# Four graph layers in one kernel: node arrays moved as 112 and 13 partitions, two score spreads placed beside the scans, source nodes of the sorted edges on GpSimd

## The diff under test

Every move of a node array with 125 partitions (load of `x`, the stores of `h_table`, `xt_table`, `hh_table` and `out`) becomes two transfers, of partitions 0 to 111 and 112 to 124. The 19 pairs of operations for the source nodes go from VectorE, where they stood before layer 2's product, to GpSimd, after layer 1's sums; the operations before and after them on VectorE move ahead of layer 1's statistics. In layer 3 ScalarE selects groups 0 and 1 of the next chunk before it waits for the exponents of the current one, and TensorE spreads them before it waits for the exponentials, no longer between the first sums.

```diff
+        SPREAD = ((0, 112), (112, WN))
+        def moved_in_two(eng, out_, in_, signal):
+            for lo, hi in SPREAD:
+                eng.dma_start(out_[lo:hi], in_[lo:hi]).then_inc(signal, 16)
...
-            sp.dma_start(h_table.rearrange("(w p) d -> p w d", p=WN), h[:]).then_inc(s_table, 16)
+            moved_in_two(sp, h_table.rearrange("(w p) d -> p w d", p=WN), h, s_table)
...
(gpsimd, before the gathers of layer 2)
+            pool.wait_ge(s_src_lane, 1)
+            for w in range(1, NW):
+                pool.drain()
+                nc.gpsimd.tensor_scalar(past, position, offset[:, w:w + 1], float(WN), ALU.is_ge, ALU.mult)
+                pool.drain()
+                last = nc.gpsimd.tensor_tensor(src_nodes, src_nodes, past, ALU.add)
+            last.then_inc(s_src_f, 1)
...
(scalar, attention)
                     words.load(c + 1, 1 - p)
+                    for b in range(2):
+                        select_and_load(c + 1, b, 1 - p)
                     act.wait_ge(s_argc, c + 1)
                     nc.scalar.activation(run, top, ACT.Exp).then_inc(s_expc, 1)
...
                     if not tail:
-                        for b in range(CHUNK):
-                            select(b, words.of(1 - p, b), c + 2)
-                            act.wait_ge(s_sel, visits.now())
-                            load_dst(CHUNK * c + 2 * CHUNK + b, b)
+                        for b in range(2, CHUNK):
+                            select_and_load(c + 1, b, 1 - p)
                         scores(c + 1, i + p, 1 - p)
...
(tensor, attention)
                     words.load(c + 1, 1 - p)
+                    pe.wait_ge(s_lrelu, c + 1)
+                    for k in range(2):
+                        spread_s_dst(k, words.of(1 - p, k))
                     pe.wait_ge(s_expc, c + 1)
...
-                    pe.wait_ge(s_lrelu, c + 1)
-                    for b, spread in enumerate(((0, 1), (2, 3), (4,), (), ())):
+                    for b, spread in enumerate(((2,), (3,), (4,), (), ())):
                         sum_group(c, p, b)
...
(vector, before layer 2's product)
-            dve.wait_ge(s_posi, 1)
-            dve.drain()
-            for w in range(1, NW):
-                V.tensor_scalar(low, place, offset[:, w:w + 1], float(WN), ALU.is_ge, ALU.mult)
-                dve.drain()
-                V.tensor_tensor(flat(src_f[:]), flat(src_f[:]), low, ALU.add)
-                dve.drain()
             staged_and_taken(stage_h(2), take2)
...
+            dve.wait_ge(s_src_f, 1)
             sums(2, D, rel_idx, lambda i, b: None)
```

More of the change, by code:

```diff
@@ L60, in gnn_kernel @@
         start_table = nc.dram_tensor("start_table", (NG + CHUNK, GE + 1), F32, kind="Internal").ap()
-        dst_table = nc.dram_tensor("dst_table", (NG + CHUNK, GE), F32, kind="Internal").ap()
+        dst_table = nc.dram_tensor("dst_table", (NG + 2 * CHUNK, GE), F32, kind="Internal").ap()
         tile_table = nc.dram_tensor("tile_table", (2, NG, GT), F32, kind="Internal").ap()
@@ L254, in gnn_kernel @@
         s_share, s_prefix, s_digits, s_digits_t, s_moves = (sem(n) for n in ("shares_ready", "shares_summed", "digits_ready", "digits_turned", "moves_ready"))
-        s_lane, s_turn, s_turned, s_perm, s_posi = sem("lanes_ready"), sem("turns_ready"), sem("edges_turned"), sem("permuted_out"), sem("positions_ready")
+        s_lane, s_turn, s_turned, s_perm, s_src_lane, s_src_f = sem("lanes_ready"), sem("turns_ready"), sem("edges_turned"), sem("permuted_out"), sem("src_lanes_ready"), sem("src_nodes_ready")
         s_begun = sem("gathers_begun")
@@ L389, in _ @@
                 sp.dma_start(raw[:, i, :], a[n].rearrange("(g e) -> g e", e=GE)).then_inc(s_edges, 16)
-            sp.dma_start(x[:], a["x"].rearrange("(w p) d -> p w d", p=WN)).then_inc(s_x, 16)
+            moved_in_two(sp, x, a["x"].rearrange("(w p) d -> p w d", p=WN), s_x)
             tiles_w = tile_table.rearrange("t g j -> g t j")
@@ L401, in _ @@
             sp.dma_start(dst_table[0:NG, :], flt[:, 0, :]).then_inc(s_dst_t, 16)
-            sp.dma_start(dst_table[NG:NG + CHUNK, :], flt[0:CHUNK, 0, :]).then_inc(s_dst_t, 16)
+            sp.dma_start(dst_table[NG:NG + 2 * CHUNK, :], flt[0:2 * CHUNK, 0, :]).then_inc(s_dst_t, 16)
             sp.wait_ge(s_flt, 2)
@@ L455, in store_xt @@
                 sp.wait_ge(s_ev, EV_BASE[2] + R // 2 * (2 * i + b + 1))
-                sp.dma_start(xt_h[bass.ds(2 * i + b, 1), :, :].rearrange("w p c -> (w p) c"),
-                             xt_out[:, b, :]).then_inc(s_xt[b], 16)
+                moved_in_two(sp, xt_h[bass.ds(2 * i + b, 1), :, :].rearrange("w p c -> (w p) c"), xt_out[:, b, :], s_xt[b])
             pairs(sp, store_xt)
@@ L465, in store_hh @@
                 sp.wait_ge(s_ev, EV_BASE[3] + 2 * i + b + 1)
-                sp.dma_start(hh_h[bass.ds(2 * i + b, 1), :, :].rearrange("w p d -> (w p) d"),
-                             hh_out[:, b, :]).then_inc(s_hh[b], 16)
+                moved_in_two(sp, hh_h[bass.ds(2 * i + b, 1), :, :].rearrange("w p d -> (w p) d"), hh_out[:, b, :], s_hh[b])
             pairs(sp, store_hh)
             sp.wait_ge(s_x_new[3], 1)
-            sp.dma_start(out.rearrange("(w p) d -> p w d", p=WN), x[:]).then_inc(s_out, 16)
-            sp.wait_ge(s_out, 16)
+            moved_in_two(sp, out.rearrange("(w p) d -> p w d", p=WN), x, s_out)
+            sp.wait_ge(s_out, 32)
         @block.gpsimd
@@ L557, in _ @@
             nc.gpsimd.memset(acc[:], 0.0).then_inc(s_zero[1], 1)
-            gathers(1, h_table, D, [(s_table, 16)])
+            gathers(1, h_table, D, [(s_table, 32)])
             pool.wait_ge(s_perm, 1)
-            nc.gpsimd.iota(moves[:, 2, :, :].rearrange("p g j -> p (g j)"), [[TE, NG * GT]], base=0, channel_multiplier=1,
-                           allow_small_or_imprecise_dtypes=True).then_inc(s_posi, 1)
+            past, _, position, _ = (moves[:, k, :, :].rearrange("p g j -> p (g j)") for k in range(4))
+            src_nodes = src_f[:].rearrange("p g j -> p (g j)")
+            nc.gpsimd.iota(position, [[TE, NG * GT]], base=0, channel_multiplier=1, allow_small_or_imprecise_dtypes=True)
             pool.wait_ge(s_nb, NB_BASE[1] + NW)
             nc.gpsimd.memset(acc[:], 0.0).then_inc(s_zero[2], 1)
-            gathers(2, xt_table, D, [(s_xt[b], 16 * NW // 2) for b in range(2)])
+            pool.wait_ge(s_src_lane, 1)
[5 more added lines that the diff above has]
+            last.then_inc(s_src_f, 1)
+            gathers(2, xt_table, D, [(s_xt[b], 32 * NW // 2) for b in range(2)])
             pool.wait_ge(s_x_new[2], 1)
@@ L568, in _ @@
             for b in range(2):
-                pool.wait_ge(s_hh[b], 16 * NW // 2)
+                pool.wait_ge(s_hh[b], 32 * NW // 2)
             def gather_att(c, i, p, tail):
@@ L768, in scores, with select_and_load @@
                     load_penalties(c + 1)
+                def select_and_load(c, b, p):
+                    select(b, words.of(p, b), c + 1)
+                    act.wait_ge(s_sel, visits.now())
+                    load_dst(CHUNK * c + CHUNK + b, b)
                 words = Words(act)
@@ L777, in attention_sorted @@
                 for b in range(CHUNK):
-                    select(b, words.of(0, b), 1)
-                    act.wait_ge(s_sel, visits.now())
-                    load_dst(CHUNK + b, b)
+                    select_and_load(0, b, 0)
                 scores(0, 0, 0)
@@ L1273, in _ @@
             V.tensor_copy(span_f[:, 2:3], span_f[:, 2:3]).then_inc(s_flt, 1)
-            dve.wait_ge(s_x, 16)
+            dve.wait_ge(s_x, 32)
             with dve.Fori(0, NW) as w:
@@ L1550, in _ @@
             pairs(dve, stage1)
+            low, high, place, spare2 = (flat(moves[:, k, :, :]) for k in range(4))
+            V.tensor_copy(ints(spare2), high)
+            dve.drain()
+            V.tensor_single_scalar(ints(high), ints(spare2), 15, ALU.bitwise_and)
+            V.tensor_single_scalar(ints(spare2), ints(spare2), 4, ALU.arith_shift_right)
+            dve.drain()
+            V.scalar_tensor_tensor(flat(rel_idx[:, 0:NG, :]), ints(high), 2048.0, low, ALU.mult, ALU.add)
+            V.tensor_copy(flat(src_f[:]), ints(spare2)).then_inc(s_src_lane, 1)
+            for q in range(2):
+                V.tensor_copy(span_f[:, q:q + 1], place_of_group[:, q:q + 1])
+            dve.drain()
+            span(offset[0:NG, 1:NW])
+            V.tensor_copy(span_f[:, 0:1], span_f[:, 0:1]).then_inc(s_flt, 1)
             with dve.Fori(0, NC) as c:
@@ L1653, in take2 @@
                 if not first:
-                    dve.wait_ge(s_xt[b], 16 * i)
+                    dve.wait_ge(s_xt[b], 32 * i)
                 for q in range(R // 2):
@@ L1658, in take2 @@
                     V.tensor_copy(xt_out[:, b, 2 * D * q:2 * D * q + 2 * D], bank[2 + q][0:WN, :]).then_inc(s_ev, 1)
-            low, high, place, spare2 = (flat(moves[:, k, :, :]) for k in range(4))
-            V.tensor_copy(ints(spare2), high)
-            dve.drain()
```

(15 more changed lines are left out.)

## The program it belongs to

```python
h = jnp.maximum(_layernorm(x), 0.0)
x = x + _L0_gnn_ref(h, edge_index, ...)                     # mean over incoming edges, two products
h = jnp.maximum(_layernorm(x), 0.0)
x = x + _L1_gnn_ref(h, edge_index, edge_attr_256, ...)      # sum of relu(h[src] + edge_attr), MLP 256-512-256
h = jnp.maximum(_layernorm(x), 0.0)
x = x + _L2_gnn_ref(h, edge_index, edge_type_8, ...)        # xt = h @ weight[r]; sum at row=src of xt[type, dst]
h = jnp.maximum(_layernorm(x), 0.0)
x = x + _L3_gnn_ref(h, edge_index, ...)                     # attention over incoming edges

# _L3_gnn_ref, 8 heads of 32
hh = (x @ W).reshape(n, H, D)
s_src = jnp.einsum('nhd,hd->nh', hh, a_src)
s_dst = jnp.einsum('nhd,hd->nh', hh, a_dst)
scores = jax.nn.leaky_relu(s_src[src] + s_dst[dst], negative_slope=0.2)
m = jax.ops.segment_max(scores, dst, num_segments=n)
e = jnp.exp(scores - m[dst])
alpha = e / jax.ops.segment_sum(e, dst, num_segments=n)[dst]
out = jax.ops.segment_sum(hh[src] * alpha[:, :, None], dst, num_segments=n)
# then + x, layernorm, elu
```

## Baseline

| what | value |
| --- | --- |
| median of three runs | 4241.68 us |
| profiled execution, its own time | 4239.37 us |
| its span | 4237.4 us |
| busy: TensorE / VectorE / GpSimd / ScalarE | 66% / 56% / 49% / 24% |
| layer 2's product, 2022 to 2200 us: share of the 16 DMA engines, rate | 0.29, 118 GB/s |
| GpSimd idle before its first gather of layer 2 | 334.75 us |
| VectorE idle for `x` to land, at 32.24 us | 3.94 us |
| store of `out_x` issued at | 4214.25 us |
| attention, 3200 to 4130 us: busy TensorE / VectorE / GpSimd / ScalarE | 618.66 / 553.51 / 535.63 / 263.60 us |

### Its profile

The page is one execution under the profiler, slowest core; times in us unless marked ns, Lnnn a source line. Parts: engine busy times, 40 slices in busy tenths (PEclk is TensorE's granted clock), DMA queues, the critical chain, the costliest instruction groups (busy, mean ns, idle before and its releaser), DMA issues.

```text
span 4237.4 us, 60694 instructions
## 1 busy us (share of the span) xinstructions
PE 2799.9 (66%) x10665; PEld 1814.2 (43%) x10666; DVE 2363.7 (56%) x5547; ACT 1005.1 (24%) x2233; POOL 2094.6 (49%) x2048
## 2 busy tenths in 40 slices
PE   3567888667777777774866666666446766676651
PEld 1235555545555555542334444444224443443441
DVE  6986686567776666645422222222436665655566
ACT  1000111145555555443000000000122333232210
POOL 0640070077777666600027777777157776555510
PEclk9768888889999899986987777777668887878785
DMA  2000000065555555500233333333046555454420
GB/s 69 0 0 0 0 0 0 16 198 186 181 184 170 158 159 162 155 4 20 105 117 105 105 105 105 105 105 105 26 128 158 147 144 134 117 130 107 116 60 24
DMA packets 214465, 414.27 MB, mean 98 GB/s; under 512 B 39056, under 2 KB 133402, under 8 KB 211808
## 3 DMA queue, kind: packets, MB, share of 16 engines
q0 software_dynamic: 90000, 248.44, 21.5%
q1 hardware_dynamic: 103588, 119.59, 8.7%
q10 hardware_dynamic: 20720, 44.83, 3.1%
HBM read 383.52 MB, written 29.20 MB: 97 GB/s over the span
## 4 chain that ended last, share of the span: by engine, by line
PE 33%; issue 17%; DVE 15%; POOL 14%; DVEq 9%; ACT 6%; DMA 3%; ACTq 1%; POOLq 0%; SPq 0%
POOL stage L551 13%; PE psum L979 6%; PE psum L1131 6%; PE psum L885 4%; PE psum L920 3%; PE psum L1052 3%; PE psum L909 3%; PE psum L1117 3%; DVE stage L1412 2%; ACT hT L655 2%; ACT hT L656 2%; DVE stage L1410 2%; POOL stage L577 1%; DVE hT L1533 1%; DVEq L1410 1%
## 5 line engine op out<-in xcount | busy, mean ns | idle before, releaser
L551 POOL DMA_INDIRECT stage<-xt_table,slot x625 | 591.0, 946 | 524.8 <-issue 522.4
L577 POOL DMA_INDIRECT stage<-hh_table,slot x625 | 607.1, 971 | 460.6 <-issue 281.6
L551 POOL DMA_INDIRECT stage<-h_table,slot x625 | 677.4, 1084 | 308.9 <-issue 214.6
L885 PE MATMUL psum<-stage,onehot 128*125 128x256 f32 x1710 | 495.3, 446 | 231.4 <-DMA stage<-xt_table,slot 124.8
L979 PE MATMUL psum<-hT 128*128 128x313 f16 x2500 | 412.9, 326 | 212.5 <-ACT hT L656 212.5
L1365 DVE TENSOR_TENSOR acc<-acc,psum 125x256 f32 x290 | 122.1, 421 | 701.2 <-PE psum L885 675.8
L885 PEld LDWEIGHTS psum<-stage,onehot 128*125 128x125 f32 x1710 | 365.4, 221 | 342.2 <-issue 149.1
L1410 DVE TENSOR_SCALAR stage<-hT,block_base,moves 128x500 f16 x776 | 357.7, 461 | 154.0 <-issue 79.8
L885 PE MATMUL psum<-stage,nodesT_b 128*125 128x256 f32 x1170 | 338.1, 445 | 124.6 <-DMA stage<-xt_table,slot 91.9
L979 PEld LDWEIGHTS psum<-hT 128*128 128x128 f16 x2500 | 256.8, 106 | 372.4 <-ACT hT L656 253.0
L909 PE MATMUL psum<-stage 128*125 x776 | 302.0, 504 | 171.0 <-DVE stage L1412 154.9
(11 more groups left out here) (316 smaller groups left out, 3871.1 us busy)
## 6 DMA issues: line engine op xcount, KB each, us to landing
stage<-in_edge_attr SPq DMA_DIRECT2D x125, 640.0 KB
hT<-dst_table ACTq DMA_DIRECT2D x130, 312.5 KB
xt_table<-hT SPq DMA_DIRECT2D x20, 1000.0 KB
stage<-h_table,slot POOLq DMA_INDIRECT x625
stage<-xt_table,slot POOLq DMA_INDIRECT x625, 2.7
stage<-hh_table,slot POOLq DMA_INDIRECT x625
nodes_b<-start_table ACTq DMA_DIRECT2D x130, 20.0 KB
hh_table<-hh_out SPq DMA_DIRECT2D x20, 128.9 KB
```

The costliest lines, as they stand in the source:

```text
L551: pool.indirect_dma_start(rows[:, b, j, 0:width], None, table, bass.IndirectOffsetOnAxis(ap=slot[:, b, j:j + 1], axis=0)).then_inc(s_rows[ ...
L577: pool.indirect_dma_start(rows_att[:, CHUNK * p + b, j, :], None, hh_table, bass.IndirectOffsetOnAxis(ap=slot[:, CHUNK * p + b, j:j + 1], ...
L885: last = nc.tensor.matmul(bank[6 + b % 2][0:WN, 0:width], onehot[b % 2][:, j, 0:WN], rows[:, b, j, 0:width], start=(j == 0), stop=(j == GT ...
```

## Measured

New time over old: 0.9722, so faster.

The changed kernel takes 4126.86 us (median of eight runs, 4116.8 to 4136.13) against 4244.72 us in the same comparison: ratio 0.9722, interval 0.9707 to 0.9737, that is 118 us less. The profiled execution has a span of 4123.7 us, 113.7 us under the one of before.

The account below looks back on a forecast made before the run. The prediction saw time lost to stores on few DMA engines, source nodes on VectorE while TensorE stands still, and attention's waits for group sums, capped by GpSimd's gathers. 36 + 32 + 80 = 148 us gave 4094 us, range 4050 to 4155 us.

Parts of the forecast that it names:

- the 6 us that the prediction read off an ordinary chunk: Attention loop: placing two selects and spreads beside the scans would take about 6 us off an ordinary chunk.
- The forecast of 80 us: Attention in layer 3: moving two selects and spreads out of the sums' loop gains 3.3 us a chunk, 80 us in all.
- the cap that the prediction named: Attention: GpSimd's 25 gathers of 1.27 us, 31.8 us a chunk, limit the gain; its 179.1 us of slot waits is all.
- The prediction's other caution: Attention: where group 0 or 1 has a second window, the select waits for a spread; exponentials come some 3 us later.
- The way to a slower kernel that the prediction named: Attention: second windows make exponentials 7 us late in most chunks, losing 175 us; time 4349 us; chance of slower 0.03.
- All 32 us are kept: Before layer 2's product: moving 19 source-node pairs from VectorE to idle GpSimd shortens the gap by about 32 us, all kept.
- 36 us were counted: Node-array moves split into 112 and 13 partitions: some 36 us gained over h_table, out, xt_table and the load of x.
- The prediction's own terms, 14, 14, 6 and 3.94 us: Split moves: 14 us at h_table's store, 14 at out's, about 6 at xt_table's, 3.94 of VectorE's wait for x.

## Afterwards

### Why the prediction was right, and which terms were mis-sized

**What made the kernel faster.** 65 us of the 118 come from the order of work in attention. With that part alone put back the kernel took 4191.4 us, against 4126.9 us with it and 4242.7 us without any of the change. The rest, by times that both traces have and not by runs with these parts alone, is the source nodes' move from VectorE to GpSimd (about 22 us) and the moves in 112 and 13 partitions (about 27 us: 10.6 at `h_table`, 5.3 at `xt_table`, 10.6 at the end).

**Attention: the mechanism was right in the main, the term was 65 us and not 80.** The prediction said that the second group's sum stands behind two spreads that wait for ScalarE's selects, and that two spreads fit beside the scans. The sixth chunk of the kernel before, an ordinary one, on TensorE (start us, us, engine, line, operation, count, idle before and its releaser):

```profile
3323.11 4.64 PE L1131 MATMUL psum<-stage,nodesT_b 128*127 128x264 f32 x10 [3.64 <-DVE stage L1860]
3327.69 2.35 PE L1117 MATMUL psum<-hT,s_dst_wide 125*40 125x512 f32 x8
3329.97 2.49 PE L1131 MATMUL psum<-stage,onehot 128*127 128x264 f32 x10
3332.39 2.65 PE L1117 MATMUL psum<-hT,s_dst_wide 125*40 125x512 f32 x8
3334.97 2.49 PE L1131 MATMUL psum<-stage,nodesT_b 128*127 128x264 f32 x10
```

The second sum starts 6.9 us after the first and the third 11.9 us after it, two spreads before each. The same chunk of the changed kernel:

```profile
3282.61 4.55 PE L1148 MATMUL psum<-stage,nodesT_b 128*127 128x264 f32 x10 [4.42 <-DVE stage L1874]
3287.09 1.27 PE L1134 MATMUL psum<-hT,s_dst_wide 125*40 125x512 f32 x4
3288.29 2.49 PE L1148 MATMUL psum<-stage,onehot 128*127 128x264 f32 x10
3290.71 1.27 PE L1134 MATMUL psum<-hT,s_dst_wide 125*40 125x512 f32 x4
3291.91 2.49 PE L1148 MATMUL psum<-stage,nodesT_b 128*127 128x264 f32 x10
3294.33 1.27 PE L1134 MATMUL psum<-hT,s_dst_wide 125*40 125x512 f32 x4
3298.76 1.29 PE L1158 MATMUL psum<-ident,s_src_c 128*40 128x128 f32 x10 [3.15 <-ACT s_src_c L776]
```

Here they follow after 5.7 and 9.3 us. TensorE did not wait for selects in this chunk even before; it does so where a group has a second window, as in the eleventh, where the second sum came 9.7 us after the first (3504.95 to 3514.64), behind three spreads:

```profile
3513.44 1.27 PE L1117 MATMUL psum<-hT,s_dst_wide 125*40 125x512 f32 x4 [2.03 <-ACT hT L751]
```

In the changed kernel it is 5.3 us there. Over the 24 chunks that spread for a next one, the second group's sum starts 8.4 us after the first before and 6.6 us after the change, the third 15.7 and 11.7 us. So 4 us of the loop between the sums went, and not the 6 us that the prediction read off an ordinary chunk.

The forecast of 80 us came from 3.3 us in every chunk, what GpSimd's gathers were thought to leave of the 6. That evenness is the term that was mis-sized. From one exponential to the next it was 34.74 us on the mean in the first eleven chunks of the kernel before and 43.17 us in the last thirteen; the prediction worked with 37 us for all and a floor of 31.8 us, 25 gathers of 1.27 us. In the first eleven only 28.3 us of GpSimd's 179.1 us of waits for slots lay, 2.6 us a chunk, and the change gained 1.5 us a chunk (33.28 us). TensorE's wait of 3.15 us above comes from there: it is for the scores that ScalarE copies out of gathered rows, and ScalarE had waited 7.87 us for these rows. In the first eleven chunks it waited 56.6 us for rows, against 16.0 before, while GpSimd's gathers and their issue filled 352.2 of 366.1 us. In the last thirteen the change gained 3.8 us a chunk (39.39 us). With four tiles gathered in place of five the first eleven fall to 31.61 us and the last thirteen stay (39.24 us); the kernel takes 4108.9 us, 18 us less, and with the old order of work four tiles save 4 us, within the noise. So the cap that the prediction named is there, and it cost about 18 us. The prediction's other caution, that a second window in group 0 or 1 holds the exponentials back, is seen in five of 25 chunks, 15.4 us in all between the end of VectorE's subtraction and the exponentials (2.1 to 4.0 us each). One of them:

```profile
3443.43 0.82 DVE L1860 TENSOR_TENSOR moves<-moves 40x640 f32<-40x640 f32 x1
...
3444.90 0.21 ACT L761 ACTIVATE s_dst_wide<-s_dst 125x8 f32 x1 [8.27 <-PE psum L1134]
...
3447.24 0.74 ACT L782 ACTIVATE moves<-moves 40x640 f32<-40x640 f32 x1 [0.49 <-ACT hT L764]
```

ScalarE's select of the second window waits 8.27 us for a spread, begins only when the exponents are ready at 3444.25, and the exponentials start 3.0 us late. The way to a slower kernel that the prediction named, 7 us late in most chunks, did not come.

**Source nodes: 32 us were counted and about 22 us came.** "All 32 us are kept" is the step that failed. VectorE's first copy of nodes for layer 2's product did come 40.7 us earlier, of which 32 us are this part and 8.7 us the lead from before. But the copies of the transposed nodes to SBUF, which the product needs, stand on ScalarE behind its normalisation of all 20 windows:

```profile
1977.92 9.93 ACT L607 ACTIVATE h<-x,shift,rstd  x20 [0.88 <-DVE shift L1227]
1978.55 0.29 DVE L1684 COPY nodes_b<-h 125x256 f32<-125x256 f32 x1 [0.95 <-ACT h L607]
1978.96 0.72 PEld L875 LDWEIGHTS psum<-ident,nodes_b 125*128 125x128 f32 x4 [7.82 <-issue]
...
1987.76 0.62 ACT L617 ACTIVATE nodesT_b<-psum 128x250 f32<-128x250 f32 x2
1988.16 0.50 PEld L1069 LDWEIGHTS psum<-stage,nodesT_b 128*125 128x125 f32 x2 [8.48 <-ACT nodesT_b L617]
```

Before, the normalisation ran in the shadow of VectorE's 19 pairs; once they were gone it became what the product waits for: 9.6 us lie between the first copy of nodes and the product, in place of 1.5. Another 1.2 us went to two small VectorE operations of layer 1's statistics, which ran at the same time as GpSimd's pairs and took 0.90 and 0.63 us in place of 0.16 us each.

**The moves: 36 us were counted and about 27 us came.** (The prediction's own terms, 14, 14, 6 and 3.94 us, add up to 38.) The mechanism, 112 partitions over 16 DMA engines and 125 over five, is shown: with 115 and 10 partitions the kernel took 4169.9 us, 43 us more, and the store of `h_table` takes 23.78 us (12.22 with 112 and 13, 22.75 with 125), and in the store of `out` the 16 engines are busy to 0.33 with 115 and 10 as with 125, against 0.98 with 112 and 13. The Trainium skill, page "DMA: Bandwidth & Descriptors", section "Why a DMA increments its semaphore by 16 and not by 1", says that a transfer uses the largest number of engines up to 16 that divides its slowest dimension, which is 16 for 112 and 5 for 125 and 115; the shares agree. Mis-sized were the rate of one engine and the end of the pair. The prediction scaled 25 rows for an engine to 8 at an equal rate, but in the store of `out` five engines moved 116 GB/s, 23 GB/s each, and sixteen moved 302 GB/s, 19 GB/s each; then came a tail of 3 us with a share of 0.26. So a store of 2.56 MB takes about 12 us, not 9, and the stretches of `h_table` and `out` gave 10.6 us each in place of 14. The load of `x` gave nothing, where 3.94 us were counted: VectorE's work on the edges, which precedes the statistics of `x`, began at 13.69 us in place of 10.93, when the edges had landed. That `x` over all engines shares theirs with the edges' loads is the likely cause: with `x` in 115 and 10 partitions this work began at 11.15 us. The statistics of `x` started only 1.0 us sooner, and by the store of `h_table` the kernel was 0.7 us behind.

The prediction's sum was 148 us and the kernel gained 118 us; the time, 4126.9 us, is within the range given, 4050 to 4155 us. All three gains were there and all three terms too large, so the range held by its width and not by errors that cancelled. Most terms were too large in one way: a removed wait was priced at its full length, and the next one in line took a part back. The stores were too large in another: one DMA engine among sixteen was taken to be as fast as one among five. And the attention term spread over all chunks a gain that GpSimd had room for mainly in the later ones.

### What to carry to other kernels

When work is taken off the path, look at each engine's own program order for what it still does before its next step: an engine hidden so far (here ScalarE's 20 normalisations) sets the new pace. In a loop over several engines, move the short operations that others wait for out from between the long ones and into a stretch where their engine idles, and then compute the next engine's floor (here GpSimd's 25 gathers of 1.27 us) before counting the gain. Compute it for each part of the loop, not for the mean chunk. A move of a tile whose partition count has no large divisor up to 16 can be worth splitting, but only if the large part deals over all engines (125 into 112 and 13 here; 115 and 10 cost 43 us more).

### What the runs showed of the hardware

GpSimd held up VectorE. In the changed kernel a VectorE operation on 128x625 integers, 0.49 us long in the kernel before, took 4.70 us while GpSimd cleared `acc`:

```profile
1845.57 4.70 DVE L1574 TENSOR_SCALAR moves<-moves 128x625 int32<-128x625 int32 x1
```

```profile
1845.15 4.77 POOL L570 MEMSET acc<- 125x5280 f32 x1 [13.12 <-DVE nodes_b L1567]
```

Both ended at about the same time. The Trainium skill, page "SBUF — State Buffer", section "Who interferes with whom", says that the pair of ports which the two engines share is an exclusive lock for the operations that use it, and this row agrees: the VectorE operation ended 0.35 us after the GpSimd one. Not every overlap is a full wait: beside GpSimd's pairs, a VectorE operation with two inputs of 128x4 numbers took 0.63 us in place of 0.16 and ended 1.6 us before the GpSimd operation that it had started beside, which a lock held to the end of an operation does not explain. The 4.70 us cost nothing here, because VectorE caught up before the last statistics of layer 1 were needed.

A transfer can also occupy the engine that issues it: for the 2.56 MB of `h_table` SyncE was occupied for 16.30 us by the pair of 115 and 10 partitions and for 3.77 us by that of 112 and 13, while one transfer of 125 took it 0.29 us. But then the five loads issued right behind took it 23.74 us, against 9.43 us behind 115 and 10 and 10.42 us behind 112 and 13. Store and loads together are 24.0 us with 125, 25.7 with 115 and 10, and 14.2 with 112 and 13, so most of the difference between 125 and 115 lies in which issue shows it.

In both kernels the copy of the weights follows the start of the exponentials after a shorter time in one chunk and a longer one in the next, by turns (2.5 and about 5.5 us before, mostly 2.3 and 5.1 us after); the loop's body holds two chunks. The longer idle time before it is put down to issue. Nothing was run to find its cause.
